# A graph network layer: 48 of 50 source tiles dense in groups of six, the rest of the edges through columns

### What does this kernel compute?

```python
def _pna_layer(h, src, dst, WM, bM, WU, bU, g_t, b_t, Wmix, bmix, g_o, b_o):
    msg = jnp.concatenate([h[src], h[dst]], axis=1) @ WM + bM
    deg = jax.ops.segment_sum(jnp.ones(src.shape[0], h.dtype), dst, num_segments=n)
    s = jax.ops.segment_sum(msg, dst, num_segments=n)
    mean_sq = jax.ops.segment_sum(msg * msg, dst, num_segments=n) / denom
    ...
    mx = jax.ops.segment_max(msg, dst, num_segments=n)
    mn = jax.ops.segment_min(msg, dst, num_segments=n)
    agg = jnp.concatenate([mean, mx, mn, std, var, s], axis=1)
    h_neigh = jnp.concatenate([agg, agg * amp, agg * att], axis=1)
    hu = jnp.concatenate([h, h_neigh], axis=1) @ WU + bU
    hbn = _batchnorm(hu * (1.0 / math.sqrt(n)), g_t, b_t)
    out = jax.nn.leaky_relu(hbn @ Wmix + bmix, 0.01) + h
    return jax.nn.relu(_batchnorm(out, g_o, b_o)) + h
h = jnp.maximum(_layernorm(x, axis=-1), 0.0)
x = x + four layers of h
```

### What was edited?

Two of the 50 tiles (24 and 49, one of each half) are no longer dense: all their edges go into the lists, so there are more columns. A group is six tiles, with six PSUM banks, four one-hot buffers and eight groups a chunk. The columns of the late half of `accL` may be gathered as soon as the table is stored; the early half is cleared by ScalarE and not GpSimd. The keys and the lists are made without the transposing and converting copies, and the lists are loaded straight into place as integers. Stores of the first layer's table, weights, loads of the dense results and of the sums are issued by ScalarE's queue. VectorE's first chunk of the next layer stands at the end of the loop's body. The core of the diff:

```diff
-RING = 5
-STREAM, GROUPS = 5, TILES // RING
+DENSE_BATCHES = HALF // BATCH
+DENSE = 2 * BATCH * DENSE_BATCHES
+RING = 6
+STREAM, GROUPS = 4, DENSE // RING
...
-        kinds = [0.0] + [kinds[k - 1] * (TILES - k + 1) / TILES + kinds[k] * k / TILES for k in range(1, ROUND + 1)]
+        kinds = [kinds[0] * (TILES - DENSE) / TILES] + [kinds[k - 1] * max(DENSE - k + 1, 0) / TILES + kinds[k] * (TILES - max(DENSE - k, 0)) / TILES for k in range(1, ROUND + 1)]
...
+LEAD = [g for g in COL_GROUPS if g[1] >= HALF][:14]
+COL_GROUPS = LEAD + [g for g in COL_GROUPS if g not in LEAD]
-COL_SPANS = [(132, 616), (56, 574)]
+COL_SPANS = [(62, 578), (28, 556)]
...
-        G, SB = [bank[2 + i] for i in range(RING)], bank[7]
+        G, SB = [bank[1 + i] for i in range(RING)], bank[7]
...
# SyncE, first layer
                     for g in range(GROUPS):
                         keep(g, g % STREAM)
                         fetch_after(0, g)
-                        if g < BATCHES:
-                            store_table(l, g)
-                    load_weights(l)
...
                     for g in range(GROUPS):
-                        load_dense(l, g * RING)
...
# ScalarE
+                with act.If(l < 1):
+                    for m in range(BATCHES):
+                        store_table(m)
+                evacuate(0)
+                store_chunk(0)
+                clear_sums()
+                load_weights(l)
+                with act.Fori(1, NCH - 1) as c:
                     evacuate(c)
                     store_chunk(c)
+                for g in range(len(M_GROUPS) - 1):
+                    load_dense(g)
+                wait(act, "lf_sc", (l + 1) * (16 * RT))
+                for g in range(5):
+                    for a in range(2):
+                        nc.scalar.dma_start(Lv[0:NP, a, 5 * g:5 * g + 5, :],
+                                            left3[:, a * HALF + 5 * g:a * HALF + 5 * g + 5, :]).then_inc(l_ld[g], 16)
+                evacuate(NCH - 1)
+                store_chunk(NCH - 1)
+                load_dense(len(M_GROUPS) - 1)
...
# GpSimd
-            nc.gpsimd.dma_start(XP[:, :, :], pos_d.rearrange("(p t) f -> p t f", t=RT)).then_inc(S["pos_ld"], 16)
+            nc.gpsimd.dma_start(lists[:, :], pos_d.rearrange("(p t) f -> p (t f)", t=RT)).then_inc(S["pos_ld"], 16)
...
                 wait(pool, "tab_st", (l + 1) * (32 * BATCHES))
-                wait(pool, "hi_done", (l + 1) * BATCHES)
-                wait(pool, "split_done", (l + 1) * BATCHES)
-                cleared_by(nc.gpsimd.memset(soon[:, :, 0:2 * D], 0.0))
-                cleared_by(nc.gpsimd.memset(soon[:, :, 2 * D:3 * D], -HUGE))
-                cleared_by(nc.gpsimd.memset(soon[:, :, 3 * D:4 * D], HUGE))
-                pool.sem_inc(S["acc_ready"])
...
# VectorE, preparation
-            step(nc.vector.tensor_copy(as_int(s16[0]).rearrange("p (j t) -> p t j", t=TILES), as3(KA)))
+            step(nc.vector.tensor_tensor(as_int(s16[0]), as_int(s16[1]), within, ALU.mult))
...
-            ins = nc.vector.tensor_scalar(code.bitcast(I16).rearrange("p (q a j) -> p a j q", a=2, j=ROUND),
-                                          eq16.rearrange("p (j a q) -> p a j q", a=2, q=HALF), float(64 * P + 1), None, ALU.add)
+            ins = nc.vector.tensor_scalar(code.bitcast(I16), eq16, float(64 * P + 1), None, ALU.add)
...
-            nc.vector.copy_predicated(PAYB[:, :, 0:ROUND].rearrange("p t j -> p j t"), by_place(real).bitcast(I32), by_place(left_f))
+            nc.vector.copy_predicated(listed_f, real.bitcast(I32), left_f).then_inc(S["own_done"], 1)
...
# VectorE, the loop
+            dense_part(0, True, range(1))
+            with dve.Fori(0, LAYERS) as l:
+                with dve.If(l < 1):
+                    dense_part(l, True, range(1, NCH))
+                with dve.If(l > 0):
+                    dense_part(l, False, range(1, NCH))
+                node_part(l)
+                with dve.If(l < LAYERS - 1):
+                    dense_part(l + 1, False, range(1))
```

More of the change, by code:

```diff
@@ L135, in blocks_of @@
     return [a * HALF + j for a in range(2) for j in range(j0, j0 + n)]
-ORDER = [s for m in range(BATCHES) for s in blocks_of(m)]
-BATCH_AT = [m for m in range(BATCHES) for _ in blocks_of(m)]
+ORDER = [s for m in range(DENSE_BATCHES) for s in blocks_of(m)]
+BATCH_AT = [m for m in range(DENSE_BATCHES) for _ in blocks_of(m)]
+APART = [s for m in range(DENSE_BATCHES, BATCHES) for s in blocks_of(m)]
 def build(nc, x, src, dst, WM, bM, WU, bU, gamma_t, beta_t, Wmix, bmix, gamma_o, beta_o, out):
@@ L411, in _ @@
                 fetch_numbers(0, g, g)
[L413 to L430, removed]
             def store_table(l, m):
@@ L445, in fetch @@
             def fetch(l, c, g, ahead):
-                wait(sp, "dense_done", (l * NCH + c) * TILES + g * RING + 2 * RING)
+                wait(sp, "dense_done", (l * NCH + c) * DENSE + g * RING + 2 * RING)
                 sp.dma_start(BK[g % STREAM][0:NP + 1, :],
                              ohd[ds(ahead, 1), :, :].rearrange("o p n -> (o p) n")).then_inc(oh_ld[g % STREAM], 16)
[L452 to L465, removed]
             def blank_rows(l):
@@ L501, in _ @@
                             fetch(l, c, g, c * GROUPS + g + STREAM)
[L502 to L506, removed]
+                    for g in range(GROUPS - STREAM):
+                        fetch(l, NCH - 1, g, (NCH - 1) * GROUPS + g + STREAM)
                 for b in range(STREAM):
                     sp.wait_ge(oh_st[b], 16 * NCH * GROUPS // STREAM)
+                wait(sp, m_ld[-1], l * 32 + 32)
                 for g in range(STREAM):
@@ L586, in table_part, with load_weights @@
                     ins.then_inc(S["hi_done"], 1)
+                def load_weights(l):
+                    wait(act, "w_free", l + 1)
+                    for h in range(2):
+                        r = slice(64 * h, 64 * h + 64)
+                        one = lambda v: v.rearrange("l k n -> (l k) n")
+                        nc.scalar.dma_start(W[r, W_BB + 64 * h:W_BB + 64 * h + 64], one(WM[ds(l, 1), 64:128, :])).then_inc(S["w_rest"], 16)
+                        nc.scalar.dma_start(W[r, W_U0 + 64 * h:W_U0 + 64 * h + 64], one(WU[ds(l, 1), 0:64, :])).then_inc(S["w_rest"], 16)
+                        nc.scalar.dma_start(W[r, W_MIX + 64 * h:W_MIX + 64 * h + 64], one(Wmix[ds(l, 1), :, :])).then_inc(S["w_rest"], 16)
+                        for c, pair in enumerate(PAIRS):
+                            agg_w = WU[ds(l, 1), 64:64 + 3 * AGGS * D, :].rearrange("l (s k f) n -> (l k f) s n", s=3, k=AGGS)
+                            k0 = pair[h] * D
+                            nc.scalar.dma_start(W[r, W_U + c * 192:W_U + (c + 1) * 192].rearrange("p (s n) -> p s n", s=3),
+                                         agg_w[k0:k0 + D, :, :]).then_inc(S["w_rest"], 16)
+                        with nc.allow_non_contiguous_dma(reason="one value per partition"):
+                            for o, v in ((C_BMIX, bmix), (C_GT, gamma_t), (C_BT, beta_t), (C_GO, gamma_o), (C_BO, beta_o), (C_BU, bU)):
+                                nc.scalar.dma_start(W[r, o:o + 1], v[ds(l, 1), :].rearrange("l (k n) -> (l k) n", n=1)).then_inc(S["w_rest"], 16)
+                    nc.scalar.dma_start(W[:, W_BM:W_BM + D], bM[ds(l, 1), :].to_broadcast([P, D])).then_inc(S["w_rest"], 16)
@@ new lines, in clear_sums @@
+                def clear_sums():
+                    wait(act, "tab_st", (l + 1) * (32 * BATCHES))
+                    wait(act, "hi_done", (l + 1) * DENSE_BATCHES)
+                    wait(act, "split_done", (l + 1) * DENSE_BATCHES)
+                    soon = acc3[:, 0:HALF, :]
+                    for o, v, n in ((0, none, 2 * D), (2 * D, least, D), (3 * D, most, D)):
+                        nc.scalar.copy(soon[:, :, o:o + n], v.unsqueeze(1).to_broadcast([P, HALF, n])).then_inc(S["acc_ready"], 1)
@@ L593, in _, with load_dense @@
                     table_part(m)
-                with act.Fori(0, NCH) as c:
+                def load_dense(g):
+                    j0, j1, after = M_GROUPS[g]
+                    chunks = NCH - 1 if j1 * 2 * NP <= (NCH - 1) * CH else NCH
+                    wait(act, "dense_done", (l * NCH + NCH - 1) * DENSE + after + RING)
+                    wait(act, "st_m", (l * NCH + chunks) * 16 + 16)
+                    wait(act, "st_s", (l * NCH + chunks) * 16 + 16)
+                    r = slice(j0 * 2 * NP, j1 * 2 * NP)
+                    for k, v in enumerate((MT, ST)):
+                        nc.scalar.dma_start(v[:, r], dense_d[k, :, r]).then_inc(m_ld[g], 16)
+                with act.If(l < 1):
[6 more added lines that the diff above has]
+                with act.Fori(1, NCH - 1) as c:
                     evacuate(c)
                     store_chunk(c)
+                for g in range(len(M_GROUPS) - 1):
+                    load_dense(g)
+                wait(act, "lf_sc", (l + 1) * (16 * RT))
+                for g in range(5):
```

(93 more changed lines are left out.)

230 lines of the change are left out of this document (116 added, 114 removed).

### What did one profiled run look like?

How to read it: one execution, slowest core, us unless ns; L and a number is a source line. 1 busy time by engine, 2 the same in 40 slices (tenths; PEclk the granted TensorE clock), 3 DMA queues, 4 the chain that set the end, 5 groups by cost and what they waited for, 6 DMA issues and landing times.

```text
span 5312.9 us, 79116 instructions
## 1 busy us (share of the span) xinstructions
PE 4014.0 (76%) x19240; PEld 2032.1 (38%) x19240; DVE 3521.1 (66%) x7797; ACT 437.2 (8%) x1329; POOL 2252.0 (42%) x2258
## 2 busy tenths in 40 slices
PE   0054888888857888888687888888686888888776
PEld 0022333333345433333255433333255433333345
DVE  6795577777746666666466666666466666666556
ACT  2001000000014000000014000000015000000014
POOL 6204155666530355555600355555600355555510
PEclk9986998899978999999798999999898999999888
DMA  5004677777750344444350344444350344444350
GB/s 158 10 10 131 187 203 190 195 196 198 208 178 31 113 123 123 124 123 123 123 167 28 112 128 126 118 119 122 125 171 23 116 121 120 122 123 123 127 174 25
DMA packets 303036, 668.53 MB, mean 126 GB/s; under 512 B 82191, under 2 KB 180677, under 8 KB 302435
## 3 DMA queue, kind: packets, MB, share of 16 engines
q1 hardware_dynamic: 206432, 447.80, 28.7%
q0 software_dynamic: 81280, 191.65, 13.4%
q10 hardware_dynamic: 14976, 25.67, 1.4%
HBM read 517.17 MB, written 151.72 MB: 126 GB/s over the span
## 4 chain that ended last, share of the span: by engine, by line
PE 46%; another core or an unknown queue 25%; DVE 12%; issue 11%; POOL 2%; ACT 2%; DMA 1%; DVEq 1%; SPq 0%; ACTq 0%; POOLq 0%
PE bank L1512 21%; PE bank L1519 19%; PE bank L1592 2%; DVE scr L1189 2%; POOL accL L699 1%; DMA RE<-vd 1%; PE bank L1567 1%; DVE RE L1015 1%; DVE rows L1245 1%; PE bank L1581 1%; DVE accL L971 1%; DVE accL L972 1%; DVEq L346 0%; DVE accL L1241 0%
## 5 line engine op out<-in xcount | busy, mean ns | idle before, releaser
L1512 PE MATMUL bank<-RE,split 126*128 126x482 bf16 x7800 | 2113.9, 382 | 642.6 <-DVE scr L1189 376.1
L1189 DVE TENSOR_TENSOR scr<-scr,bank 128x482 f32<-128x482 f32 x2496 | 1601.8, 650 | 1336.3 <-remote 631.0
L768 POOL DMA_INDIRECT rows<-table,lists x1828 | 1820.1, 996 | 1514.5 <-DVE accL L1250 989.1
L1519 PE MATMUL bank<-RE,split 125*128 125x482 bf16 x7800 | 2117.1, 382 | 149.1 <-ACT scr L566 94.3
L1512 PEld LDWEIGHTS bank<-RE,split 126*128 126x128 bf16 x7800 | 760.6, 100 | 1619.5 <-issue 888.3
L1519 PEld LDWEIGHTS bank<-RE,split 125*128 125x128 bf16 x7800 | 781.0, 100 | 1059.1 <-issue 290.8
L566 ACT COPY scr<-bank 128x482 f32<-128x482 f32 x52 | 29.2, 561 | 4103.1 <-remote 1792.8
L1245 DVE SCALAR_TENSOR_TENSOR rows<-CNT,rows 128x384 f32<-128x384 f32 (+2 forms) x664 | 342.7, 516 | 0.6 <-issue 0.5
L1250 DVE TENSOR_TENSOR accL<-accL,rows 128x384 f32<-128x384 f32 (+2 forms) x664 | 342.4, 516 | 0.5
L733 POOL MEMSET accL<- 128x3328 f32 x4 | 11.5, 2872 | 630.8 <-DVE hT L1423 630.5
L1592 PE MATMUL bank<-W,rows 128*125 128x192 f32 x1200 | 236.4, 334 | 9.9 <-ACT rows L614 9.9
(11 more groups left out here) (267 smaller groups left out, 2380.2 us busy)
## 6 DMA issues: line engine op xcount, KB each, us to landing
RE<-ohd SPq DMA_DIRECT2D x395, 593.1 KB
RE<-vd SPq DMA_DIRECT2D x130, 593.1 KB
ohd<-RE SPq DMA_DIRECT2D x130, 593.1 KB
rows<-table,lists POOLq DMA_INDIRECT x1828
dense_d<-scr ACTq DMA_DIRECT2D x104, 241.0 KB
accL<-left POOLq DMA_DIRECT2D x40, 625.0 KB, 21.5
table<-accL SPq DMA_DIRECT2D x48, 250.0 KB
split<-dense_d SPq DMA_DIRECT2D x16, 750.0 KB
```

The source lines that it names most:

```text
L768: nc.gpsimd.indirect_dma_start(ring[:, b * GC + k, :], None, table, bass.IndirectOffsetOnAxis(ap=lists[:, c:c + 1], axis=0)).then_inc(col_ ...
L1189: nc.vector.tensor_tensor(accM[k % 2], accM[k % 2], G[k % RING][:, 0:CH], ALU.max).then_inc(S["g_used"], 1)
L1512: ins = nc.tensor.matmul(G[k % RING][:, 0:CH], split[0:NP + 1, ORDER[k], q, 0:2 * D], columns_of(k, NP + 1), start=q == 0, stop=q == 2)
L1519: ins = nc.tensor.matmul(SB[:, 0:CH], split[0:NP, ORDER[k], q, D:3 * D], columns_of(k, NP), start=k == 0 and q == 0, stop=k == TILES - 1 a ...
```

### What were the times without the change?

| | before |
|---|---|
| median of 3 runs | 5330.7 us (5326.1 to 5340.34) |
| the profiled execution's own time | 5314.71 us |
| its span | 5312.9 us |
| PE busy | 4014.0 us (76%) |
| VectorE (DVE) busy | 3521.1 us (66%) |
| GpSimd (POOL) busy | 2252.0 us (42%) |
| granted TensorE clock, mean | 0.901 |

### What was predicted before the run?

TensorE was taken to set the pace in the dense stretch. Terms 160 + 30 - 32 + 30 + 25 + 25 + 10 = 248 us took 5330.7 to about 5085 us, range 4960 to 5200.

### What happened to the run time?

New time over old: 1.0252, so slower.

The changed kernel takes 5468.6 us (5466.1 to 5474.3), the kernel before 5333.0 us in the same comparison: a ratio of 1.0252, 95% interval 1.0241 to 1.0264. It became slower by 2.5%; its profiled span is 5447.1 us, 134.2 us longer.

| | before | after | change |
|---|---|---|---|
| start to the first dense product | 473 | 405 | -68 |
| dense parts of the four layers | 1060, 1025, 1026, 1029 | 1056, 1041, 1043, 1035 | +35 |
| last dense to first mixing product | 140, 134, 135, 134 | 180, 179, 178, 179 | +173 |
| mixing to the next dense part or the end | 38, 38, 38, 43 | 36, 35, 36, 44 | -6 |

What follows compares the result with a forecast made beforehand.

Steps and rivals of the forecast that it cites:

- the sixth bank: Idle time before the dense line of products: an added PSUM bank should take some of it, 30 us counted.
- relief for SyncE at the first layer: Before the first layer: weights' issues leave the queue on which the numbers' load waits, gaining 25 us.
- Both have room in the stretch: Dense stretch: VectorE and GpSimd can absorb 46 more columns a layer; 8 us a layer charged, 32 us in all.
- 26 tiles of 1.52 us: Dense stretch: two tiles dropped in each of 13 chunks save 40 us a layer, 160 us in four.
- The stall of the scatter stays: Between chunks 10 and 12: waits of 55 us, read as one-hot loads slowed by the sums' scatter, remain; no gain.
- Ahead of and in the first layer 80 us: Before and at the first layer: transposing operations and searches 30 us, numbers' load 25 us, VectorE's pause at the branch 25 us.
- half of VectorE's 49.8 us pause: At the first layer's branch: straight-line code may save half of VectorE's pause, 25 us.
- The borders: Transitions between layers: a gain of 10 us.
- The named way to slower: Gathers pace each layer at 905 us, the 62 us scatter slides behind the dense part: about 5400 us; slower given 0.05.

### Why was the prediction wrong?

I forecast 5085 us, 248 us faster; it is 136 us slower. Two steps failed: of the 384 us between forecast and result 173 belong to the first and 193 to the second.

The main cause is that ScalarE, which evacuates the last chunk and begins the node part (the way from the last dense to the first mixing product), was given the loads of the results in front of that work: the node part became 40 to 45 us longer in each layer, 173 us in all, where I had put nothing. With these loads back on SyncE's and GpSimd's queues alone, the kernel took 5321.7 us instead of 5468.6 us and was level with the kernel before (0.9981, 0.9960 to 1.0002).

The second cause is that the 50 added gathers a layer (GpSimd's loads of 128 rows) took back all that the two dropped tiles gave: I forecast 158 us less in the four dense parts (160 for tiles, 30 for the sixth bank, 32 charged for columns) and they became 35 us longer. With 51 gathers a layer left out and everything else kept, the kernel took 5279.2 us. With both undone the ratio was 0.9659, near the 0.954 that I had forecast for the whole change; that run leaves out sources which the result needs.

- **The results on ScalarE's queue: no term at all.** I read the move of DMA issues only as relief for SyncE at the first layer (25 us). The step that failed is leaving out what ScalarE itself does next. In the kernel before TensorE waited 1.5 us for the last evacuation of the second layer. After, it waits 22.3 us for it, behind 29.3 us of issuing, and VectorE then waits 23.4 us for ScalarE's first moments, behind a store's landing and another load.
- **"Both have room in the stretch", 8 us a layer charged for the columns: mis-sized.** It was true of VectorE: with its joins of the gathered rows kept and only 51 gathers left out, the four dense parts fell by 39, 55, 53 and 39 us. It was wrong of GpSimd, although that is busy only 504 of 906 us there. A gather cost 0.9 us of dense time (189 us for 204 gathers), of the 1.3 us (1.0 and a gap of 0.3) that it takes to issue, so 50 cost some 46 us a layer and not 8. Half the bytes in each gather changed nothing (5465.8 us, ratio 1.0266). Holding GpSimd with clears of a spare piece of memory in the place of those gathers, longer than they had held it, cost the gain again (ratio 1.0285). Busy share was no measure of room: GpSimd waits for slots, then catches up in unbroken runs, and in their later part the other engines' operations come late. With a break before every third gather, VectorE stood 16 us a layer with finished products before it instead of 232 (chunks 1 to 10), but it waited 950 us for rows instead, and the ratio stayed at 1.0266. What in an unbroken run holds the other engines up was not found; halving the bytes excludes only the amount moved.
- **26 tiles of 1.52 us, 40 us a layer, and 30 us in all for the sixth bank: not separable.** With about as many gathers as before (456 for 457) the four dense parts were 43, 39, 37 and 33 us shorter than in the kernel before, 38 us a layer for the 47 that both terms promise. Idle time of the products that VectorE ends fell from 376 us on one line to 89 us on both, but "issue" on both rose from 289 us (52 of them ahead of the very first product) to 533 us. The granted clock in the second layer's stretch went from 0.92 to 0.90, and to 0.93 with 51 gathers less.
- **The stall of the scatter stays: the size was right, the reading wrong,** 66 us with TensorE busy 27, for 63 and 24. I took it for one-hot loads slowed by the scatter. In the kernel before, VectorE began at 2621.3 us on a tile whose products had ended at 2605.1 us: it was VectorE that stood beside GpSimd's 50 scatters, the same hold-up as beside the gathers.
- **Ahead of and in the first layer 80 us: about half came.** 68 us came before the first dense product, but the first chunk became 38 us longer; the second, where the load of numbers was to gain 25 us, became 8 us shorter. I put half of VectorE's 49.8 us pause down to a branch. The kernel before issued the scatter of the lists throughout this pause, and ScalarE's copies stood beside it too; after the change tiles two to five stand there, 8.5 to 16.1 us each. The borders gave 6 us for 10.
- **The named way to slower,** about 5400 us with gathers pacing and the scatter sliding behind the dense part, had the right engine for half of it and the wrong form: the scatter still ended 68 us ahead of the end of the second layer's dense part, and the gathers made themselves felt inside the column stretch. That its time is near the measured one is luck; it has no term for ScalarE.

### What carries over to other kernels?

Before a DMA issue is moved to an engine that also computes, follow that engine's own instruction stream: every wait and every issue stands in front of its next evacuation, and at the end of a stage others wait for that. Where a helper's results are consumed in a fixed order beside the main work, take its issue time as the first estimate of what more of it costs, even when its busy share is 56%, as here; the quickest test is to leave out just the helper's part and keep the consumer's. A trade of tiles for gathers would break even here at about 41 gathers a layer (an estimate: 38 us of dense time by 0.92 us a gather); the change paid 50. And when an engine stands, look whether its data were there: a label like "unknown queue" hid for two places of this kernel that the wait was not for data.

### What did the runs show of the hardware that was not expected?

While GpSimd issues indirect transfers without a break, operations of the other engines come late though their data are there. VectorE: a tile whose products had ended at 2605.1 us was taken at 2621.3 us, beside the scatter in the kernel before. ScalarE: copies that stood 11.4 and 21.1 us beside the scatter of the lists, with their products ended. TensorE, after the change: products of one tile 1.4 us apart for 0.2. Tiles take 4.06 us on average at the seventh to ninth gather of a run, for 1.08 us between runs, and up to 16.8 us beside a run of 50. GpSimd busy with clears did not do this (1.05 us a tile), and halving the bytes of each gather did not lessen it. TensorE's own share is not given by the runs alone: products of one tile were late by 9 us a layer before the change, beside runs of gathers as long, and by 101 us after.

The Trainium skill, "SBUF — State Buffer", section "SBUF: two separate sides", warns that VectorE's operations in a two-port mode can keep GpSimd from writing the descriptors of its DMAs. No run here shows that: a gather's own time hardly moved (996 ns before, 1007 after), and it is VectorE, ScalarE and TensorE that are late.
